# One region in place of two at the start of a two-layer graph kernel, the usual path directly behind the branch, and meetings without GpSimd's drain

**Trace summary.** How to read it: one execution, slowest core, us unless ns; L and a number is a source line. 1 busy time by engine, 2 the same in 40 slices (tenths; PEclk the granted TensorE clock), 3 DMA queues, 4 the chain that set the end, 5 groups by cost and what they waited for, 6 DMA issues and landing times. The chain is left out here.

```text
span 758.0 us, 13463 instructions
## 1 busy us (share of the span) xinstructions
PE 543.5 (72%) x3703; PEld 421.4 (56%) x3703; DVE 636.9 (84%) x1712; ACT 503.0 (66%) x1116; POOL 491.4 (65%) x698
## 2 busy tenths in 40 slices
PE   4656675767566675766667593246999999999982
PEld 4655565656456564655557452145666666566661
DVE  2799999999999999999999923356789999999865
ACT  1677888888888878888888711034665666766744
POOL 2047878787878787878787730677777777775010
PEclk9756758686877766767675797558999999999997
DMA  9864757575657475757575411233322223322001
GB/s 299 163 233 151 239 170 239 168 239 168 226 181 241 165 240 167 233 173 236 171 241 166 98 30 7 43 68 64 68 53 62 52 64 74 64 62 50 22 15 42
DMA packets 52518, 103.23 MB, mean 136 GB/s; under 512 B 16083, under 2 KB 43238, under 8 KB 48358
## 3 DMA queue, kind: packets, MB, share of 16 engines
q1 hardware_dynamic: 42214, 81.12, 31.8%
q0 software_dynamic: 10240, 21.32, 13.5%
HBM read 96.05 MB, written 6.36 MB: 135 GB/s over the span
## 5 line engine op out<-in xcount | busy, mean ns | idle before, releaser
L513 POOL DMA_INDIRECT G<-messages,idx x160 | 161.2, 1008 | 86.9 <-DVE idx L653 51.8
L1568 POOL DMA_INDIRECT maskT<-node_table,idx_all x160 | 164.6, 1029 | 74.2 <-issue 47.5
L741 ACT ACTIVATE maskT<-psT 128x1024 bf16 (+1 forms) x128 | 130.6, 1020 | 42.7 <-PE psT L875 42.4
L875 PE MATMUL psT<-identb,sg 128*128 128x128 bf16 x1024 | 98.2, 254 | 84.4 <-ACT sg L734 81.9
L592 DVE FIND_INDEX8 pos<-pay,A 128x8 uint32<-128x1024 f32 x128 | 155.3, 1214 | 0.0
L734 ACT ACTIVATE sg<-A 128x1024 bf16<-128x1024 f32 x128 | 134.8, 1053 | 6.6 <-issue 4.5
L875 PEld LDWEIGHTS psT<-identb,sg 128*128 128x128 bf16 x1024 | 77.2, 116 | 105.8 <-ACT sg L734 95.0
L492 POOL TENSOR_SCALAR S<-iota,rec_all,wt 128x64 f32<-128x64 f32 x180 | 101.6, 574 | 0.0
L2023 PE MATMUL psS<-maskT 128*128 128x256 f32 x384 | 96.5, 404 | 0.2
L2023 PEld LDWEIGHTS psS<-maskT 128*128 128x128 f32 x384 | 74.3, 200 | 13.1 <-issue 1.8
L908 PE MATMUL psY<-G,S 128*64 128x129 f32 x384 | 64.6, 427 | 0.0
(11 more groups left out here) (214 smaller groups left out, 1236.1 us busy)
## 6 DMA issues: line engine op xcount, KB each, us to landing
A<-in_adj SPq DMA_DIRECT2D x32, 2048.0 KB
G<-messages,idx POOLq DMA_INDIRECT x160
maskT<-node_table,idx_all POOLq DMA_INDIRECT x160, 2.6
messages<-maskT SPq DMA_DIRECT2D x8, 258.0 KB, 6.5
mt<-messages SPq DMA_DIRECT2D x32, 64.5 KB, 9.2
maskT<-in_x SPq DMA_DIRECT2D x8, 256.0 KB, 5.1
node_table<-hrow SPq DMA_DIRECT2D x32, 64.0 KB
A<-node_table SPq DMA_DIRECT2D x7, 256.0 KB, 3.4
```

Source lines behind the costliest of these rows:

```text
L513: pool.indirect_dma_start(G[:, b, c, :], None, msg_d[:, :], bass.IndirectOffsetOnAxis(ap=idx[:, b, c:c + 1], axis=0))\
L741: act.activation(m["maskT"][:, 8 * g:8 * g + 8, bass.ds(t * P, P)], psT[:, g % 2, :].rearrange("p (j i) -> p j i", i=P), ACT.Copy, scale=f ...
L875: last = pe.transpose(psT[:, g % 2, j * P:(j + 1) * P], sg[:, g % 2, j * P:(j + 1) * P], m["identb"][:, :])
L1568: pool.indirect_dma_start(G[:, t % GB, c, :], None, padded_d[:, :], bass.IndirectOffsetOnAxis(ap=e["idx"][:, t, c:c + 1], axis=0))\
```

**Old kernel.**

| what | value |
|---|---|
| time, median of 3 runs | 762.07 us (760.43 to 762.68) |
| profiled execution | 759.68 us |
| its span in the profile | 758.0 us |
| mean granted TensorE clock | 0.794 of full speed |
| VectorE busy | 636.9 us, 84% of the span |
| TensorE busy (matmul) | 543.5 us, 72% |
| ScalarE busy | 503.0 us, 66% |
| GpSimd busy | 491.4 us, 65% |

**Reference program.**

```python
def _L0_gnn_ref(z, dist_matrix, W, B):
    msg = z @ W + B
    sens = sensitivity(dist_matrix, MU, SIGMA)   # exp(-(1/r - 1/mu)^2 / (2 sigma^2))
    weights = jnp.where(dist_matrix < CUTOFF, sens, 0.0)
    return weights @ msg
...
# _L1_gnn_ref, with node_adj = edge_adj = adj, dn = de = diag(adj), and *_norm the adj without its diagonal
    node_support = node_adj_norm @ h
    edge_output = _gru_cell(node_support, h, edge_Wih, edge_Whh, edge_bih, edge_bhh)
    edge_support = _gat_head(h, node_adj_norm, edge_adj_norm, gat_W[0], gat_a[0])
    for i in range(1, HEADS):                    # HEADS = 3
        edge_support = edge_support + _gat_head(h, node_adj_norm, edge_adj_norm, gat_W[i], gat_a[i])
    edge_support = edge_support / HEADS
    node_output = _gru_cell(edge_support, h, node_Wih, node_Whh, node_bih, node_bhh)
    return de[:, None] * edge_output + dn[:, None] * node_output
...
x = _layernorm(x + _L0_gnn_ref(x, adj, L0_gnn_W, L0_gnn_B), axis=-1)
x = _layernorm(x + _L1_gnn_ref(x, adj, adj, ...), axis=-1)
```

**Modification.** The two first regions become one: the first loads, the constants of GpSimd and those of VectorE are now the beginnings of the engines' programs in `extract`. The engines wait for them by semaphores. The group 0 of `x` is loaded ahead of the weights; the identity is made first. The integer patterns and `past` get room in tiles that are not yet in use. ScalarE waits for the constants and runs a small activation before its first copy. The branch is turned round, so that `second_layer` stands directly behind it and the dense path in the Else. All blocks are opened with `no_gpsimd_drain=True`.

```diff
         with ExitStack() as ctx:
             bufs = extract_buffers(ctx, sb, sem)
-            with ExitStack() as start:
-                constants(nc, start, sb, sem, m, bufs, d)
             w = extract(nc, ctx, sb, ps, sem, m, bufs, d, table_d, padded_d, msg_d)
         unfit = nc.values_load(m["flag"][0:1, 0:1], min_val=0, max_val=1)
-        with nc.If(unfit != 0), ExitStack() as dense:
+        with nc.If(unfit == 0):
+            with ExitStack() as both:
+                def sem_fast(name, ctx):
+
+                    return both.enter_context(nc.semaphore(name))
+
+                second_layer(nc, both, sb, ps, sem_fast, m, w, table_d, padded_d, out)
+        with nc.Else(), ExitStack() as dense:
...
-        with nc.Else():
-            with ExitStack() as both:
-                second_layer(nc, both, sb, ps, sem, m, w, table_d, padded_d, out)
...
+def first_loads(sp, m, bufs, d):
+
     W0, B0, gw, a6 = bufs["W0"], bufs["B0"], bufs["gw"], bufs["a6"]
...
+    rows = d["x"].rearrange("(t p) c -> p t c", p=P)
+    sp.dma_start(x_group(m, 0), rows[:, 0:4, :]).then_inc(bufs["s_part"][0], 16)
+    sp.dma_start(W0[:, 0:P], d["L0_gnn_W"]).then_inc(bufs["s_w0"], 16)
+    sp.dma_start(B0[:, 0:P], d["L0_gnn_B"].partition_broadcast(P)).then_inc(bufs["s_w0"], 16)
+    sp.dma_start(gw, d["L1_gnn_gat_W"].rearrange("k c e -> c k e")).then_inc(bufs["s_w0"], 16)
+    sp.dma_start(a6, d["L1_gnn_gat_a"].rearrange("k (g e) o -> (k g) (e o)", g=2)).then_inc(bufs["s_w0"], 16)
+    for g in range(1, NT // 4):
+        sp.dma_start(x_group(m, g), rows[:, 4 * g:4 * g + 4, :]).then_inc(bufs["s_part"][g // 2], 16)
+    load_rows(sp, m, bufs, d["adj"], 0)
+
+
+def constants_pool(pool, m, ints, s_iota, s_fill):
+
+    pool.memset(m["ident"][:, :], 0.0).then_inc(s_fill, 1)
+    pool.wait_ge(s_fill, 1)
+    pool.affine_select(out=m["ident"], in_=m["ident"], compare_op=ALU.not_equal, fill=1.0, base=0,
+                       pattern=[[-1, P]], channel_multiplier=1)
+    pool.memset(m["eye"][:, P:SUM], 1.0).then_inc(s_fill, 1)
...
-    block = ctx.enter_context(nc.Block())
+    s_iota, s_iotas, s_fill = (sem(n, ctx) for n in ("s_iota", "s_iotas", "s_fill"))
...
+    block = ctx.enter_context(nc.Block(no_gpsimd_drain=True))
...
     @block.sync
     def _(sp):
+        first_loads(sp, m, bufs, d)
         load_diagonal(sp, m, bufs, adj_d, 0)
...
+        constants_pool(pool, m, ints, s_iota, s_fill)
+        pool.wait_ge(s_fill, 6)
         clear(0, 0, 0)
...
+        pool.wait_ge(s_comb, 4)
...
+        constants_vector(dve, m, ints, past, s_iota, s_iotas)
         ch.link(dve.memset(pay[:, :, :], 0.0))
         dve.memset(zero[:, :], 0.0)
         dve.memset(none[:, :], 0.0).then_inc(s_none, 1)
+        dve.wait_ge(s_iotas, 3)
...
+        act.wait_ge(s_fill, 6)
+        act.activation(junk[:, 0:1], m["minus"][:, :], ACT.Copy)
         for g in range(NG):
             act.wait_ge(s_xt, g + 1)
...
     @block.tensor
     def _(pe):
+        pe.wait_ge(s_fill, 2)
+
+        def turn_x(g):
...
         pe.wait_ge(s_w0, 64)
         for k in range(HEADS):
             pe.transpose(psH[:, k * P:(k + 1) * P], gw[:, k, :], m["ident"][:, :])
...
+        pe.wait_ge(s_fill, 6)
```

More of the change, by code:

```diff
@@ L222, in gru_weights @@
     return w
[L225 to L232, removed]
-    W0, B0, gw, a6 = bufs["W0"], bufs["B0"], bufs["gw"], bufs["a6"]
-    block = ctx.enter_context(nc.Block())
[L236 to L299, removed]
@@ new lines, in constants_pool @@
+def constants_pool(pool, m, ints, s_iota, s_fill):
[4 more added lines that the diff above has]
+    pool.memset(m["eye"][:, P:SUM], 1.0).then_inc(s_fill, 1)
+    oi, ii, ei, si = ints
+    pool.iota(oi, pattern=[[0, 1]], base=0, channel_multiplier=1)
+    pool.iota(ii, pattern=[[1, EDGES]], base=0, channel_multiplier=0)
+    pool.iota(ei, pattern=[[P, CHUNKS]], base=2, channel_multiplier=1)
+    pool.iota(si.rearrange("p (g e) -> p g e", e=8), pattern=[[SEGW, SEG], [0, 8]], base=1,
+              channel_multiplier=0).then_inc(s_iota, 1)
+    pool.memset(m["ones"][:, :], 1.0)
+    pool.memset(m["minus"][:, :], -1.0)
+    pool.memset(m["power"][:, :], -0.5)
+    pool.memset(m["before"][:, :], 1.0)
+    pool.memset(m["center"][:, :], -2.0)
+    pool.memset(m["offdiag"][:, :], 1.0)
+    pool.memset(m["identb"][:, :], 0.0).then_inc(s_fill, 1)
+    pool.wait_ge(s_fill, 3)
+    for t, op, fill in (("identb", ALU.not_equal, 1.0), ("offdiag", ALU.not_equal, 0.0)):
+        pool.affine_select(out=m[t][:, 0:P], in_=m[t][:, 0:P], compare_op=op, fill=fill, base=0,
+                           pattern=[[-1, P]], channel_multiplier=1)
+    pool.affine_select(out=m["before"][:, :], in_=m["before"][:, :], compare_op=ALU.is_gt, fill=0.0,
+                       base=0, pattern=[[1, P]], channel_multiplier=-1)
+    pool.affine_select(out=m["center"][:, :], in_=m["center"][:, :], compare_op=ALU.is_gt, fill=0.0,
+                       base=0, pattern=[[1, P]], channel_multiplier=-1).then_inc(s_fill, 1)
+    pool.wait_ge(s_fill, 4)
+    pool.memset(m["before"][0:HALF, HALF:P], 0.0)
+    pool.affine_select(out=m["center"][:, :], in_=m["center"][:, :], compare_op=ALU.not_equal, fill=-1.0,
+                       base=0, pattern=[[-1, P]], channel_multiplier=1).then_inc(s_fill, 1)
+    pool.wait_ge(s_fill, 5)
+    pool.memset(m["center"][0:HALF, HALF:P], 0.0).then_inc(s_fill, 1)
@@ new lines, in constants_vector @@
+def constants_vector(dve, m, ints, past, s_iota, s_iotas):
+    oi, ii, ei, si = ints
+    dve.wait_ge(s_iota, 1)
+    dve.tensor_copy(m["own"][:, :], oi)
+    dve.tensor_copy(m["iota"][:, :], ii)
+    dve.tensor_copy(m["edge1"][:, :], ei)
+    dve.tensor_copy(m["segoff"][:, :], si).then_inc(s_iotas, 1)
+    dve.wait_ge(s_iotas, 1)
+    dve.tensor_scalar(m["halves"][:, :], m["iota"][:, 0:SLOTS], 0.5, None, ALU.mult)
+    dve.tensor_scalar(past, m["edge1"][:, :], float(HALF_EDGES + 1), -float(HALF_EDGES), ALU.is_gt, ALU.mult)
+    dve.tensor_scalar(m["first"][:, :], m["own"][:, :], float(HALF), float(HALF_EDGES), ALU.is_ge, ALU.mult)\
+        .then_inc(s_iotas, 1)
+    dve.wait_ge(s_iotas, 2)
+    dve.tensor_tensor(m["edge1"][:, :], m["edge1"][:, :], past, ALU.add)
+    dve.memset(m["shifted"][:, 0:1], 1.0)
+    dve.memset(m["back"][:, 0:1], 0.0)
+    dve.tensor_scalar(m["shifted"][:, 1:2], m["first"][:, :], -2.0, 1.0, ALU.mult, ALU.add)
+    dve.tensor_scalar(m["back"][:, 1:2], m["first"][:, :], 2.0, None, ALU.mult).then_inc(s_iotas, 1)
@@ L420, in extract @@
                        (bh[4 * j + 3:4 * j + 4, :], of_h[2:3, :])]
-    block = ctx.enter_context(nc.Block())
+    s_iota, s_iotas, s_fill = (sem(n, ctx) for n in ("s_iota", "s_iotas", "s_fill"))
+    room = m["maskT"][:, NT - 1, 0:1024].bitcast(I32)
+    ints = (room[:, 0:1], Q[:, :].bitcast(I32), room[:, 8:8 + CHUNKS], room[:, 32:32 + CAND])
+    past = room[:, 80:80 + CHUNKS].bitcast(F32)
+    block = ctx.enter_context(nc.Block(no_gpsimd_drain=True))
     def has(t, lag):
@@ L835, in _ @@
     def _(pe):
+        pe.wait_ge(s_fill, 2)
+        def turn_x(g):
+            if g % 2 == 0:
+                pe.wait_ge(s_part[g // 2], 32)
+            if g >= 2:
+                pe.wait_ge(s_xc, g - 1)
+            for j in range(FOUR):
+                last = pe.transpose(psE[:, g % 2, j * P:(j + 1) * P], x_group(m, g)[:, j, :], m["ident"][:, :])
+            last.then_inc(s_xt, 1)
         pe.wait_ge(s_w0, 64)
@@ L856, in _ @@
         for g in range(NG):
[L857 to L863, removed]
+            turn_x(g)
             if g:
```

**After the run.** Change in run time: -0.63%.

The kernel after takes 757.38 us (756.75 to 757.88, 4 runs), the kernel before 762.38 us (760.43 to 763.43, 4 runs): a ratio of 0.9937 (95% interval 0.9909 to 0.9964). It is faster by 5.0 us. The profiled execution took 756.75 us, its span is 753.6 us.

A forecast was written before the change was run, and what follows sets the result against it. It took the head to be bound by x landing, then the scan by message biases, at most the cleared tile; 3.1 + 1.5 + about 0.2 = 4.8 us off 762.07 us gave 757.3 us, between 753.5 and 760.3 us.

The forecast's parts named there:

- the first transposes: Head, TensorE's transposes of the weights: needing only identity and weights, expected at about 6 us instead of 9.46 us.
- the x transposes: Head, TensorE: start at about 9.2 us instead of 12.38 us.
- the scan: VectorE's first scan of the adjacency: from 22.24 to about 19.1 us, 3.1 us less, at most 3.9 us.
- the landing of x: Head: the second group's issue ends near 4.0 us and a group takes 5.1 us to land, bounding the x transposes.
- this shift: The scan's 3.1 us earlier start, expected to reach the end because the scan of 32 tiles keeps VectorE nine tenths busy.
- falling through into the usual path: Middle branch: saves 1.5 us, between 0 and 3, of 5.57 us from the last copy's end to the next matmul.
- the drain: GpSimd's drain at the meeting: leaving it out brings nearly nothing, since GpSimd is done at 449.5 us.
- The jump at the end: Usual path's end: jumping the dense path costs 5.6 us, branch gains nothing, 764.6 us; slower by over 0.3%: chance 0.03.
- the sum of 4.8 us: Whole kernel: 3.1 us from the head, 1.5 us from the branch and about 0.2 us, off 762.07 us.

**Why the prediction was right in its number, and where its reasons failed.**

The main cause of the gain is the head, the merging of the two first regions into one: the first transposes no longer wait behind a meeting for SyncE's last issue, TensorE turns x at 9.41 us and not at 12.38 us, and VectorE's first scan starts at 18.96 us and not at 22.24 us. The whole change without its head took 762.98 us against 757.83 us with it, beside 762.22 us for the kernel before; the head alone took 758.12 us against 761.79 us (ratio 0.9971, interval 0.9954 to 0.9988). On another chip the head alone gained only 0.9 us (interval of the ratio 0.9977 to 1.0009), in ten runs that all lay between 763.3 and 764.9 us; the trace of one of them has a low granted clock in the last sums, which cost 1.7 us. That the head makes the gain is shown by this; what it is worth alone isn't settled.

- The prediction had the first transposes at about 6 us, the x transposes at about 9.2 us and the scan at about 19.1 us, 3.1 us earlier. They came at 6.50, 9.41 and 18.96 us, 3.3 us earlier. But its bound for the x transposes, the landing of x, was not the one that held: TensorE waited for the load of the attention weights until 6.5 us, and from there to the x transposes passed 2.9 us of work on the weights, as before (6.50 to 9.41 us, 9.46 to 12.38 us), without a wait for x. That 9.2 us came so near is luck.
- It expected this shift to reach the end. It does so in part: on the mean of five traces each, 2.0 of 3.0 us are left at ScalarE's last copy, and the timed runs gain. In the first pair of traces only 0.64 us of it was left there. That pair alone would have told the wrong story: the scan's length from tile 1 to tile 31 lay between 379.7 and 384.8 us in traces of kernels that have the old head, so a difference of 2.3 us between two traces says nothing.
- It estimated that falling through into the usual path saves 1.5 us of the gap of 5.57 us, between 0 and 3. The term was mis-sized: the gap fell to 1.09 us, so 4.48 us were saved. With the branch alone turned round it was 1.03 us, and with the drain alone left out 4.86 us, so the order of the two paths makes the gap; it lies in TensorE's branch instruction, which takes 4.63 us before and 0.09 us after. The Trainium skill, page "Runtime: NRT & Kernel Launch", section "Instruction fetch mechanics", says that a taken branch to a target outside the fetched window has to wait until that page of the program is fetched; the trace agrees as far as it goes, with 4.63 us for the far path and 0.09 us for the near one on TensorE, but that this time is a fetch isn't in the records, and on the other engines the branch takes 0.07 us or less.
- The jump at the end stood in the prediction as the way to the other side, at up to 5.6 us, and not in its sum. It is real: with the branch alone turned round, the stretch from the last store's issue to the end of the span grew from 5.40 to 9.13 us, by 3.73 us, of which TensorE's jump instruction is 3.69 us, and the time fell by about 1 us (0.9984, interval 0.9956 to 1.0013). With head and drain changed and the branch left as it was, the time was 0.9948 of the kernel before, with all three, on another chip, 0.9941: the turn itself brought nothing clear of the noise.
- It gave the drain nearly nothing, since GpSimd is done at 449.5 us, long before the meeting. That is right at the branch, where the drain ends 5.9 us before ScalarE's last copy does, and wrong at the end, where it takes 7.35 us and ends last: with the drain alone left out, that last stretch fell from 5.40 to 1.96 us, by 3.44 us. That is what pays for the jump; with both it is 5.50 us, as before.
- Not in the prediction at all: with both, the time outside the span grows, from 1.7 us to 3.2 us in the median of the whole change and to 4.1 us without the head. Either one without the other leaves it at 1.7 to 2.1 us. Why isn't shown.

So that the sum of 4.8 us came so near (5.0 us measured) is in good part luck, since behind the head no term has the size that it was given: 4.5 us saved at the branch in place of 1.5 us, about 1.5 us lost outside the span, and the end unchanged only because two terms of 3.4 and 3.7 us stand against each other. The lead at the scan's start, 3.3 us, with these would make 6.3 us; the smaller lead left at ScalarE's last copy makes up for that. What remains open is about 2 us: branch and drain without the head should have gained some 2 us (4.5 us at the gap less 2.4 us outside the span), and measured 0.9998 (0.9975 to 1.0021). Its trace has 383.3 us from tile 1 to tile 31 and the low clock in the last sums; whether it does so in most executions wasn't measured.

**What to carry to other kernels.**

Here turning the branch round moved its cost to where the other path is passed: look at the end of the program, and at the time outside the span, before the saving in the middle is counted. An engine that is done early says only that a drain at this meeting is hidden, not that it is hidden at the last one, where nothing is left to hide it. Where the span varies by 2 us from one execution to the next, a ledger from two traces can't tell 2 us; take one part out of the whole change and time both side by side.

**What the runs showed of the hardware.**

- GpSimd holds VectorE up: a comparison of 128 x 32 numbers took 170 to 767 ns beside GpSimd's selections (567 ns each in the median), and 172 to 183 ns when these came later. The selections themselves took 626 ns at most. The Trainium skill, page "SBUF — State Buffer", section "🔬 SBUF: two separate sides", says that GpSimd and those VectorE instructions that run in a two-port mode, or read two inputs from SBUF, share a pair of ports, which the one that starts first holds for its whole instruction; the trace agrees, since the longest hold-up, 767 less 170 ns, is about one of GpSimd's selections, but doesn't show the mode of the comparison.
- Taking such hold-ups away brought nothing to the scan in the one trace of it: its length was 382.6 us, with 4.2 us less busy time of VectorE and as much more waiting, 2.0 us of it for GpSimd's later clearing of the next tile.
- A far branch shows in TensorE's instructions alone: 3.85 to 4.63 us in the branch instruction where the taken path stood behind the long one (six traces), 0.09 us where it stood directly behind (five), and 3.33 to 3.75 us for the jump over the long path at the end.
- GpSimd's drain took 4.16 to 4.41 us at the meeting ahead of the branch, where nothing waited for it, and 7.35 us at the last one, which waited for it.
- The last 40 matmuls ahead of the branch took 2.34 us in the kernel after and 4.03 us in the one with the merged head alone, at granted clocks of 1.00 (the level of 2.4 GHz) and 0.58 (mostly that of 1.2 GHz) in their stretches; the second execution of that same kernel that has a trace had no such loss. Three of the eleven traces have it (4.01 to 4.03 us), and why these isn't shown.
- The first eight matmuls behind the branch took 1.88 us at a granted clock of 0.50 (1.2 GHz) where TensorE had been idle for over 5 us, and 1.05 us at 1.00 (2.4 GHz) where it had been idle for less than 2 us: the shorter gap gave 0.8 us on top there; that this reaches the end isn't shown.
